# Second-layer attention scores on 32-row strips, two heads at a time

### What does this kernel compute?

```python
H, D = 16, 16                                   # heads, width of a head
qkv = einsum('bsc,oc->bso', x, w_qkv).reshape(B, S, 3, H, D)
q = layer_norm(qkv[:, :, 0], q_gamma, q_beta)
k = layer_norm(qkv[:, :, 1], k_gamma, k_beta)
v = qkv[:, :, 2]
q, k = apply_rope(q, k)
attn = softmax(einsum('bqhd,bkhd->bhqk', q * D ** -0.5, k), axis=-1)
out = einsum('bhqk,bkhd->bqhd', attn, v).reshape(B, S, C)
out = einsum('bsc,oc->bso', out, w_proj) + b_proj
```

### Which lines change?

The heads are renumbered so that heads 2u and 2u+1 lie in neighbouring 32-row strips of a half; each strip holds two heads, an even and an odd one. Keys are masked by that parity alone, once for all heads: two instructions for the estimate and two for the scores, ahead of the estimate. Both products then read only 32 rows, and the products of a pair of heads alternate between two strips and write two PSUM banks. The pair takes both banks, so a pair waits until the one before it has been read. The maxima of a pair are taken in one instruction over both banks. The shift is copied to all four strips, and added by one product of 16 rows and 512 columns per head, ahead of the scores, in place of two of 128 rows and 256 columns.

```diff
 # TensorE, middle: the estimate
-                for h in range(H):
-                    if h >= 2:
-                        pe.wait_ge(rowmax1.sem, rowmax1.at(i, h - 1))
...
-                    pe.wait_ge(kmb_ready.sem, kmb_ready.at(i, h + 1))
+                pe.wait_ge(keb_ready.sem, keb_ready.at(i, 2))
+                for u in range(8):
+                    if u:
+                        pe.wait_ge(rowmax1.sem, rowmax1.at(i, u))
...
                     for t in range(2):
-                        m = mm(PS[:, 4 + h % 2, 256 * t:256 * t + 256], q1b[:, h // 8, t * P:(t + 1) * P],
-                               kmb[:, h % 4, :])
+                        for b in range(2):
+                            c, e, k = u // 4, u // 2 % 2, 64 * (u % 2) + 32 * b
+                            m = mm(PS[:, 4 + b, 256 * t:256 * t + 256], q1b[k:k + 32, c, t * P:(t + 1) * P],
+                                   keb[k:k + 32, e, c, :])
                     m.then_inc(rough1.sem, 1)
-                    if h % 2:
-                        yield
+                    yield
 # TensorE, att1: the scores
-                for h in range(H):
-                    c = h // 8
-                    if h >= 2:
-                        pe.wait_ge(probs1.sem, probs1.at(i, h - 1))
-                    pe.wait_ge(km_ready.sem, km_ready.at(i, h + 1))
+                pe.wait_ge(ke_ready.sem, ke_ready.at(i, 2))
+                for u in range(8):
+                    c, e = u // 4, u // 2 % 2
+                    if u:
+                        pe.wait_ge(probs1.sem, probs1.at(i, 2 * u))
+                    for b in range(2):
+                        k = 64 * (u % 2) + 32 * b
+                        h = 2 * u + b
+                        mm(PS[:, b, :], stripsb[k:k + H, h:h + 1].broadcast_to([H, P]),
+                           shift1[k:k + H, 0:256].unsqueeze(1).broadcast_to([H, 2, 256]), True, False)
                     for t in range(2):
-                        o = PS[:, h % 2, 256 * t:256 * t + 256]
-                        mm(o, km[:, h % 4, t * P:(t + 1) * P], qr[:, c, 0:256], True, False)
-                        m = mm(o, identb[:, h:h + 1].broadcast_to([P, P]), shift1[:, 0:256], False, True)
-                    m.then_inc(scores1.sem, 1)
-                    yield
-                    if h % 4 == 1 and h > 4:
-                        context(h // 4 - 1)
+                        for b in range(2):
+                            k = 64 * (u % 2) + 32 * b
+                            m = mm(PS[:, b, 256 * t:256 * t + 256], ke[k:k + 32, e, c, t * P:(t + 1) * P],
+                                   qr[k:k + 32, c, 0:256], False, t == 1)
+                            if t:
+                                m.then_inc(scores1.sem, 1)
+                    yield
+                    yield
+                    if u in (2, 4, 6):
+                        context(u // 2 - 1)
+                    yield
                     yield
                 context(3)
 # VectorE, middle: keys and maxima
-                def rough_keys(h):
-                    V.tensor_scalar(kmb[:, h % 4, :], qr[:, 2 + h // 8, 0:256], headmask[:, h // 8, h:h + 1], None,
-                                    ALU.mult).then_inc(kmb_ready.sem, 1)
...
+                for e in range(2):
+                    V.tensor_scalar(keb[:, e, :, :], qr[:, 2:4, 0:256], parity[:, e:e + 1], None, ALU.mult)\
+                        .then_inc(keb_ready.sem, 1)
+                for e in range(2):
+                    V.tensor_scalar(ke[:, e, :, :], qr[:, 2:4, 0:256], parity[:, e:e + 1], None, ALU.mult)\
+                        .then_inc(ke_ready.sem, 1)
...
-                for h in range(H):
-                    if h + 2 < H:
-                        rough_keys(h + 2)
-                    dve.wait_ge(rough1.sem, rough1.at(i, h + 1))
-                    V.tensor_reduce(mtok1[:, :, h:h + 1], PS[:, 4 + h % 2, :].rearrange("p (t n) -> p t n", t=2),
+                for u in range(8):
+                    dve.wait_ge(rough1.sem, rough1.at(i, u + 1))
+                    V.tensor_reduce(mtok1[:, :, 2 * u:2 * u + 2].rearrange("p t b -> p b t"),
+                                    PS[:, 4:6, :].rearrange("p b (t n) -> p b t n", t=2),
                                     axis=AX_X, op=ALU.max).then_inc(rowmax1.sem, 1)
-                    if h % 2:
-                        yield
+                    yield
...
 # VectorE, att1: the keys of each head are gone
-                keys(0)
-                keys(1)
-                for h in range(H):
-                    if h + 2 < H:
-                        keys(h + 2)
-                    yield
-                    yield
-                yield
+                yield from idle(2 * H + 1)
```

More of the change, by code:

```diff
@@ L56 @@
 MASKED = -1e30
+ORDER1 = [8 * c + 2 * s + p for c in range(2) for p in range(2) for s in range(4)]
 SLOPES = [float(np.float32(np.float32(2.0 ** (-8.0 / H)) ** np.float32(n + 1))) for n in range(H)]
@@ L221, in build_tower @@
         headmask = table("headmask", [P, C, H])
+        parity = table("parity", [P, 2])
+        strips = table("strips", [P, H])
         collect = table("collect", [P, 4, H])
@@ L241, in build_tower @@
         identb = sb("identb", [P, H], BF16)
+        stripsb = sb("stripsb", [P, H], BF16)
         w8b = sb("w8b", [P, C, 256], BF16)
@@ L300, in build_tower @@
         qr = sb("qr", [P, 4, T])
-        km = sb("km", [P, 4, 256])
+        ke = sb("ke", [P, 2, C, 256])
         q1b = qkb[:, 0:2, :]
-        kmb = qkb[:, 4:8, 0:256]
+        keb = qkb[:, 4:8, 0:256].rearrange("p (e c) n -> p e c n", e=2)
         v1x = sb("v1x", [P, 2, H, 32])
@@ L310, in build_tower @@
         mtok1 = sb("mtok1", [P, 2, H])
+        mrep1 = sb("mrep1", [P, 2, 4, 32])
         shift1 = sb("shift1", [P, T], BF16)
@@ L386, in build_tower @@
         q1b_ready = signal("q1b_ready", 1)
-        kmb_ready = signal("kmb_ready", H)
-        km_ready = signal("km_ready", H)
+        keb_ready = signal("keb_ready", 2)
+        ke_ready = signal("ke_ready", 2)
         rough_last = signal("rough_last", 2)
         last_max = signal("last_max", 2)
-        rough1 = signal("rough1", H)
-        rowmax1 = signal("rowmax1", H)
+        rough1 = signal("rough1", 8)
+        rowmax1 = signal("rowmax1", 8)
         max1_ready = signal("max1_ready", 1)
@@ L485, in build_tower @@
         tail_chain = sem("tail_chain")
-        SETUP_DVE = 48
+        SETUP_DVE = 50
         SETUP_ACT = 4
@@ L932, in middle @@
                 pe.wait_ge(q1b_ready.sem, q1b_ready.at(i, 1))
-                for h in range(H):
-                    if h >= 2:
-                        pe.wait_ge(rowmax1.sem, rowmax1.at(i, h - 1))
-                    else:
-                        pe.wait_ge(last_max.sem, last_max.at(i, h + 1))
-                    pe.wait_ge(kmb_ready.sem, kmb_ready.at(i, h + 1))
+                pe.wait_ge(keb_ready.sem, keb_ready.at(i, 2))
+                for u in range(8):
+                    if u:
+                        pe.wait_ge(rowmax1.sem, rowmax1.at(i, u))
+                    else:
+                        pe.wait_ge(last_max.sem, last_max.at(i, 2))
                     for t in range(2):
-                        m = mm(PS[:, 4 + h % 2, 256 * t:256 * t + 256], q1b[:, h // 8, t * P:(t + 1) * P],
-                               kmb[:, h % 4, :])
+                        for b in range(2):
+                            c, e, k = u // 4, u // 2 % 2, 64 * (u % 2) + 32 * b
+                            m = mm(PS[:, 4 + b, 256 * t:256 * t + 256], q1b[k:k + 32, c, t * P:(t + 1) * P],
+                                   keb[k:k + 32, e, c, :])
                     m.then_inc(rough1.sem, 1)
-                    if h % 2:
-                        yield
+                    yield
                 pe.wait_ge(max1_ready.sem, max1_ready.at(i, 1))
                 for t in range(2):
-                    m = mm(PS[0:H, 4, t * P:(t + 1) * P], mtok1[:, t, :], ident[:, :])
+                    m = mm(PS[:, 4, t * P:(t + 1) * P], mrep1[:, t, :, :].rearrange("p a h -> p (a h)"), ident[:, :])
                 m.then_inc(max1_turned.sem, 1)
@@ L953, in middle @@
                     mm(PS[0:H, 5, 0:T], klast[:, c, :], qr[:, c, :], c == 0, False)
-                mm(PS[0:H, 5, 0:T], identb[:, :], shift1[:, :], False, True)
+                mm(PS[0:H, 5, 0:T], identb[0:H, :], shift1[0:H, :], False, True)
                 pe.wait_ge(slast_ready.sem, slast_ready.at(i, 1))
@@ L959, in middle @@
                            c == 0, False)
-                    m = mm(PS[:, 4, H * t:H * t + H], onesb[:, :], slast[:, :], False, True)
+                    m = mm(PS[:, 4, H * t:H * t + H], onesb[0:H, :], slast[0:H, :], False, True)
                 m.then_inc(last_scores.sem, 1)
@@ L1245, in middle @@
                 act.wait_ge(max1_turned.sem, max1_turned.at(i, 1))
-                A(shift1[0:H, 0:256], PS[0:H, 4, 0:256], ACT.Copy, scale=-1.0).then_inc(shift1_ready.sem, 1)
```

(36 more changed lines are left out.)

### What does the profiler show before the change?

One profiled execution on the slowest core, in us unless ns is written; L12 is line 12 of the kernel. 1 busy time (PEld: TensorE's weight loads), 2 busy tenths in 40 slices (PEclk: granted clock), 3 DMA queues, 4 the chain that ended last, 5 costly groups with the idle time before them and its releaser, 6 DMA issues.

```text
span 6135.6 us, 101495 instructions
## 1 busy us (share of the span) xinstructions
PE 5165.2 (84%) x35108; PEld 3767.9 (61%) x35108; DVE 3323.9 (54%) x11156; ACT 1643.1 (27%) x3617; POOL 769.8 (13%) x1764
## 2 busy tenths in 40 slices
PE   4788888888888888888888888888888888888567
PEld 3566666666666666666666666666666666665255
DVE  4555555566555555664555556655555555554443
ACT  2232233222322332223223322232233222321100
POOL 1201111111011111110111111101111111000000
PEclk8888899988888999888889898888898988888677
DMA  1000000000000000000000000000000000000000
GB/s 52 4 3 5 3 5 4 5 5 5 3 5 3 5 4 5 5 5 3 5 3 5 4 5 5 5 3 5 3 5 4 5 5 3 3 1 4 24 0 0
DMA packets 19027, 34.42 MB, mean 6 GB/s; under 512 B 3102, under 2 KB 12560, under 8 KB 17856
## 3 DMA queue, kind: packets, MB, share of 16 engines
q1 hardware_dynamic: 10048, 18.85, 1.0%
q10 hardware_dynamic: 8448, 8.42, 0.5%
HBM read 18.78 MB, written 8.50 MB: 4 GB/s over the span
## 4 chain that ended last, share of the span: by engine, by line
PE 61%; DVE 25%; issue 9%; ACT 4%; DMA 0%; DVEq 0%; SPq 0%; POOL 0%; ACTq 0%; POOLq 0%
PE PS L678 60%; DVE t_mtok L1601 3%; DVE t_qkb L1586 2%; DVE t_qk L1471 2%; DVE PS L1480 2%; ACT t_h L1162 1%; DVE t_smalla L1403 1%; DVE t_mtok L1480 1%; DVE t_sq L1572 1%; DVE t_qr L1574 1%; DVE t_rsum L1641 1%; ACT t_qkb L1185 1%; DVE t_y L1499 1%; ACT t_qkb L1189 1%; DVE t_smalla L1404 1%
## 5 line engine op out<-in xcount | busy, mean ns | idle before, releaser
L678 PE MATMUL PS<-t_qk 128*86 128x214 f32 (+2 forms) x3072 | 709.7, 343 | 132.4 <-issue 128.3
L678 PE MATMUL PS<-t_shift,t_identb 128*128 128x256 bf16 (+4 forms) x2592 | 696.1, 270 | 0.0
L678 PE MATMUL PS<-t_qr,t_km 128*128 128x256 f32 x2048 | 647.2, 412 | 17.3 <-ACT t_pqlast L1250 17.3
L678 PEld LDWEIGHTS PS<-t_qk 128*86 128x86 f32 x3072 | 454.8, 183 | 247.0 <-issue 177.8
L1494 DVE SCALAR_TENSOR_TENSOR t_att<-t_relm,PS 86x470 f32<-86x470 f32 x512 | 327.1, 639 | 388.5 <-PE PS L678 349.5
L1202 ACT ACTIVATE t_att<-t_att 86x470 f32<-86x470 f32 x512 | 303.7, 593 | 865.5 <-DVE t_att L1494 828.9
L678 PE MATMUL PS<-t_qkb 128*128 128x256 bf16 (+3 forms) x2560 | 413.6, 289 | 129.9 <-ACT t_qkb L1189 66.9
L1480 DVE CUSTOM_DVE_ANT_0 PS<-PS,t_biasq 86x86 f32<-86x86 f32 (+2 forms) x1536 | 436.0, 352 | 86.7 <-PE PS L678 86.4
L678 PEld LDWEIGHTS PS<-t_qkb 128*86 128x86 bf16 (+2 forms) x2560 | 228.2, 133 | 336.7 <-issue 106.9
L678 PEld LDWEIGHTS PS<-t_qr,t_km 128*128 128x128 f32 x2048 | 349.2, 203 | 118.3 <-issue 25.9
L1628 DVE TENSOR_SCALAR t_km<-t_qr,t_headmask 128x256 f32<-128x256 f32 x512 | 193.8, 409 | 386.2 <-PE PS L678 385.3
(11 more groups left out here) (305 smaller groups left out, 9216.6 us busy)
## 6 DMA issues: line engine op xcount, KB each, us to landing
t_img<-in_x SPq DMA_DIRECT2D x32, 256.0 KB, 2.6
out_tokens<-t_osb ACTq DMA_DIRECT2D x32, 172.0 KB
out_tokens<-t_osb ACTq DMA_DIRECT2D x32, 85.0 KB
t_wq<-in_wq SPq DMA_DIRECT2D x1, 1024.0 KB
t_wo<-in_wo SPq DMA_DIRECT2D x1, 1024.0 KB
t_wq<-in_ew SPq DMA_DIRECT2D x1, 1024.0 KB, 6.9
t_wo<-in_ew SPq DMA_DIRECT2D x1, 1024.0 KB, 9.0
t_biasq<-in_ew SPq DMA_DIRECT2D x1, 1024.0 KB, 12.2
```

The costliest lines, as they stand in the source:

```text
L678: return pe.matmul(o, l, r, start=start, stop=stop, skip_group_check=loose)
```

### What were the times without the change?

| | before |
|---|---|
| median of 3 runs | 6152.58 us (6138.93 to 6162.56) |
| span of the profiled execution | 6135.6 us |
| TensorE matmul busy | 5165.2 us (84%), 35108 records |
| VectorE busy | 3323.9 us (54%) |
| ScalarE busy | 1643.1 us (27%) |
| chain that ended last, by engine | PE 61%, DVE 25%, issue 9%, ACT 4% |
| masked keys of the scores, L1628 | 193.8 us on VectorE, mean 409 ns, x512 |
| masked keys of the estimate, L1586 | 186.0 us on VectorE, mean 368 ns, x512 |
| scaling of the first layer's output in att0, L1499 | 104.9 us on VectorE, mean 410 ns, x256 |
| exponential of the scores, L1267 | 304.8 us on ScalarE, mean 595 ns, x512 |
| copy and square of a projection in "first", one each | 0.38 us and 0.38 us on ScalarE |

### Faster or slower?

Slower: a run takes 8.6% more time than it did.

The change takes 6681.11 us (median of 4 runs, 6676.35 to 6701.18) against 6151.68 us: a ratio of 1.0864, 95% interval 1.0839 to 1.0889. It is slower by 529 us.

A forecast was written before the change was run, and what follows sets the result against it. The prediction took VectorE to bound the estimate and TensorE the scores. It counted 130 us from the scores and 10 from the estimate: 6152.6 - 140, about 6010 us, between 5880 and 6135 us 8 times in 10.

The forecast's parts named there:

- the overlap of two heads: Scores on TensorE: two row strips overlap almost wholly, a pair costs 1.1 us instead of 2.18, saving 280 in 32 images.
- A pair waits until both exponentials are done: Scores: a pair waits for both exponentials before it (595 ns each); one reason only about half the saving reaches the end.
- halving the gain: Scores stage: only about half of the 280 us saved should reach the end, counted as 130 us.
- its case for the other side: Scores: strips overlap little, every pair waits about 0.5 us longer for exponentials, 128 us, about 6280; slower given 0.10.
- The gain of 10 us on the estimate: Estimate: relieving VectorE gains 10 us in all, limited by the single buffer in series and four key masks coming first.
- The size of the maximum: Estimate on VectorE: one maximum over both banks takes about 1.25 us, in place of two of 0.68.
- TensorE came to bind there: Estimate: VectorE falls to 1.65 us a pair, so TensorE's two fp32 products around each pair bind, at some 1.9.

### Why was the prediction wrong?

The prediction was 6010 us, between 5880 and 6135; measured were 6681. Its main cause for a gain, the overlap of two heads, was real. Two costs outweighed it: one that it put at nothing, the clock, and one that it put too small, the wait for exponentials.

**The main cause of the loss is TensorE's clock.** This is the step that failed. The prediction summed all products at the clock of the scores' stage before, which the trace showed at 1.00, the 2.4 GHz level, held that what takes less of TensorE's time ends sooner, and had no term for the clock. Two programs that are the same instruction for instruction, one head at a time, took 6818 us with the products of estimate, scores and shift on 32-row (for the shift 16-row) strips and 6228 us with the same products on all 128 rows: 590 us, at a mean granted clock of 0.763 and 0.868. In both the clock mostly drops to the 1.2 GHz level around the start of the scores. In 21 images in a row it was back after 3.4 us on 128 rows (6.8 in one), and after 27.3 or 34.1 us on strips; in the image looked at closely, TensorE was busy for 25.6 of 26 us of that time on strips. All other products of that stage then take nearly twice as long as well: the first layer's query projections, which the change doesn't touch, went from 261.5 us before to 318.7 in the change.

Not all of the 590 us is the clock's: alternating between strips and 128 rows costs some 160 us at most (about 0.3 us for each of 512 heads, an estimate from the spacing of products at full clock). For the change itself the traces give an estimate of the shares. TensorE was busy at the lower level for 2496 us, 1255 before; with a head's two score products at 1.91 us there and 1.02 at full clock, the clock accounts for about 580 us (47% of the 1241 added). TensorE's idle time grew by 237 us, and what its work saved makes up the rest, about 280 us.

That the clock falls because of gaps is refuted: with single heads on strips TensorE was idle for 19.2 us an image, less than the 22.7 of the kernel before. The values multiplied aren't behind it either: before, a head's masked keys had the same 16 rows that aren't zero, on 128 rows, at a clock of 0.879. Which of the strip products hold it down, the fp32 scores on 32 rows or the bf16 shifts on 16, was not separated, and why the clock stays low with them stays open: in the change it was at 1.00 in a later stretch of the scores, also with strips.

**"A pair waits until both exponentials are done" was seen, but too small.** The prediction named it among its reasons for halving the gain, and priced it, at half a microsecond a pair, only in its case for the other side, as a matter of a copy and a square. TensorE waited 219.7 us, 0.86 us a pair (219.7 over 8 x 32), up to 5.17 us in one; in a wait of 4.74 us that the trace shows in full, the second exponential stood behind copies that had waited 7.36 us for VectorE. With both exponentials of a pair taken together this wait fell to 9.4 us and the kernel to 6516 us, 165 us less, at nearly the same clock (0.772). So this order is the second cause, and what is left over the kernel before in runs of the same round, 388 us, stands with the clock at 0.77.

**The overlap of row strips was right.** The prediction estimated 1.1 us for a pair of heads, from products on column strips; at full clock it took 1.18 us, against 2.18 before. The Trainium skill has this in "TensorE: Matmul & The Clock Gate", section "Why this matters for your kernels": a product with 32 rows takes as long as one with 128, and the gain is in running several at once. The trace agrees: one head's two score products on 32 and on 128 rows took 1.02 and 1.03 us at full clock, 1.91 and 1.91 us at half; the alternation with products on 128 rows, above, comes on top. But the 256 pairs of a launch save 256 us at most, at full clock, and the clock took more than that back: in pairs, with their waits, the kernel took 6529 us on 128 rows without any overlap, and 6681 us on strips with it.

**The gain of 10 us on the estimate had the wrong sign.** With the estimate alone on strips the kernel took 6218 us, a ratio of 1.014. The size of the maximum was right (1.25 us predicted, 1.226 measured), and VectorE was relieved: its maxima then waited 71.2 us for TensorE in that run (2.1 before). That wait isn't the loss, for TensorE itself waited no longer for maxima (17.3 us, 23.2 before) and was idle for 956 us in all, 970 before. As forecast, TensorE came to bind there: at the end of an estimate in the change it was busy for 10.00 of 10.00 us, VectorE for 8.38. With the estimate alone on strips it was busy 97 us longer than before, at a clock of 0.854; what lowered the clock there was not separated. Nor was the cause of the 1.2% that remains with one head at a time on 128 rows. There the parity masks and the merged shift product are left of the change, and so are the shift's copy to four strips and the products that add the shift for token 256, which read 16 rows in place of 128.

The half that carried the loss is the scores: with them alone on strips and the estimate as before, the kernel took 6673 us, as much as the whole change (ratios 1.0861 and 1.0864). The wait, too, has a line in the Trainium skill, "TensorEngine Tiling (Array Packing)", section "Performance Considerations": tiling speeds up TensorE, not the evacuation of PSUM. Here that showed as an order, and not as a lack of ScalarE's time, which was busy for 25% of the span.

### What carries over to other kernels?

A product on a strip of the array may not be worth its own time alone, as here: look at the granted clock of the stretch it stands in and at the untouched products beside it, and test by giving the same instructions all 128 rows. When two results are drained as one pair, the second drain's place in the other engine's order becomes part of the chain; put the two behind each other before judging the pair.

### What did the runs show of the hardware that was not expected?

With TensorE busy for 25.6 of 26 us on a stream in which the scores were 32-row products and their shifts 16-row ones, the granted clock stood at 0.50, the 1.2 GHz level, all that time, while the same stream on 128 rows, busy for 22.9 of 26 us, had it at 1.00, the 2.4 GHz level, after the first 3 us. And gaps alone hardly moved it: at 128 rows, pairs with 264.1 us of waits for exponentials had a mean clock of 0.864, single heads with none 0.868. And alternating between strips and 128 rows had a price of its own, 3.12 against 2.81 us for one head and the eight records of projection behind it, at full clock.
